# A turned copy of the diagonal block's inverse, made by ScalarE, for VectorE's second block product

### What does this kernel compute?

```python
def step(S, xs):
    qc, kc, vc, bc = xs
    kb = kc * bc[:, None]
    A = jnp.tril(kb @ kc.T, -1)
    U = solve_triangular(eye + A, vc * bc[:, None] - kb @ S, lower=True)
    o = qc @ S + jnp.tril(qc @ kc.T) @ U
    return (S + kc.T @ U, o)
...
x = x + _L0_attn_a_ref(_layernorm(x, axis=-1), ...)
x = x + _L0_ffn_ref(_layernorm(x, axis=-1), ...)
x = x + _L0_attn_b_ref(_layernorm(x, axis=-1), ...)
x = x + _L0_ffn_ref(_layernorm(x, axis=-1), ...)
```

### Which lines change?

Once row 15 of the diagonal blocks is done, ScalarE copies the lower right 16x16 block of the inverses with its two axes swapped into `t_low`, in space that the row steps no longer use. The four multiplies of the second block product read this copy, whose innermost axis is contiguous, in place of the block itself, whose innermost axis has a stride of 32 elements. Two semaphores go with it: `d_diag` (VectorE has ended row 15) and `d_low` (the copy is made).

```diff
+        t_low = prod_all[:, SUB * SUB:2 * SUB * SUB].rearrange("p (i l) -> p i l", i=SUB)
...
         B_SECOND = (16, 18, 22, 25, 26, 28, 29, 32)
+        B_LOW = 20
...
-                    marks["row"] = ch.mark(ve.tensor_reduce(diagonal_blocks(t_p, i, "row out"), prod[:, :, 0:i, 0:i], AXX, ALU.add))
+                    ins = ve.tensor_reduce(diagonal_blocks(t_p, i, "row out"), prod[:, :, 0:i, 0:i], AXX, ALU.add)
+                    if i < SUB - 1:
+                        marks["row"] = ch.mark(ins)
+                    else:
+                        ins.then_inc(s("d_diag"), 1)
...
-                    ch.wait(marks["row"])
+                    if k == 0:
+                        ve.wait_ge(s("d_diag"), g + 1)
+                    else:
+                        ch.wait(marks["row"])
...
                     ch.wait(marks["row"])
+                    ve.wait_ge(s("d_low"), g + 1)
                     marks["prod"] = ch.mark(ve.tensor_tensor(
                         prod2[:, 0:4 * SUB * n].rearrange("p (m i l) -> p m i l", m=SUB, i=4),
-                        bc(t_p[:, SUB:SUB + n, SUB + r0:SUB + r0 + 4].rearrange("p l i -> p i l"), 1, SUB),
+                        bc(t_low[:, r0:r0 + 4, 0:n], 1, SUB),
                         bc(corner[:, :, 0:n], 2, 4), ALU.mult))
...
+            def turned_low(g, t):
+                if t == B_LOW:
+                    act.wait_ge(s("d_diag"), g + 1)
+                    act.wait_ge(s("d_inv"), g)
+                    act.copy(t_low[:, :, :], t_p[:, SUB:C, SUB:C].rearrange("p l i -> p i l")).then_inc(s("d_low"), 1)
...
                     if 0 <= i + 1 < B:
+                        turned_low(i + 1, t)
                         apply(i + 1, 0, t)
```

### What did one profiled run look like?

One profiled execution on the slowest core, in us unless ns is written; L12 is line 12 of the kernel. 1 busy time (PEld: TensorE's weight loads), 2 busy tenths in 40 slices (PEclk: granted clock), 3 DMA queues, 4 the chain that ended last, 5 costly groups with the idle time before them and its releaser, 6 DMA issues.

```text
span 1388.4 us, 33048 instructions
## 1 busy us (share of the span) xinstructions
PE 992.2 (71%) x11963; PEld 727.7 (52%) x11963; DVE 1099.2 (79%) x3207; ACT 718.3 (52%) x1534; POOL 788.6 (57%) x670
## 2 busy tenths in 40 slices
PE   5547768678786555699999945655554599999960
PEld 2214455445555444588878832333333388878850
DVE  1487899989989885699788845898988689788845
ACT  3444354452534121567777736665664467777740
POOL 3332157666665516567777651267777747777650
PEclk9777769596876656699999976776676699999985
DMA  5101001111111102369788831112111659778839
GB/s 136 47 23 45 29 27 58 38 47 44 64 59 32 56 3 103 124 236 296 266 271 288 277 116 61 60 61 69 37 39 43 216 194 301 252 269 285 282 106 350
DMA packets 78624, 184.32 MB, mean 133 GB/s; under 512 B 16735, under 2 KB 44826, under 8 KB 68224
## 3 DMA queue, kind: packets, MB, share of 16 engines
q1 hardware_dynamic: 51280, 142.04, 30.7%
q0 software_dynamic: 17280, 35.70, 7.3%
q10 hardware_dynamic: 9904, 4.49, 1.2%
HBM read 131.20 MB, written 52.79 MB: 133 GB/s over the span
## 4 chain that ended last, share of the span: by engine, by line
PE 29%; DVE 27%; POOL 16%; issue 13%; ACT 7%; DMA 5%; SPq 1%; POOLq 0%; DVEq 0%; ACTq 0%
POOL xs L651 6%; POOL res L701 6%; PE ps L1605 5%; DMA res<-orow,idt 2%; POOL rn L634 2%; PE ps L1825 2%; PE ps L1827 2%; PE ps L1826 2%; PE ps L1837 2%; PE ps L1839 2%; PE ps L1838 2%; DVE prod L828 2%; DVE t_p L832 1%; PE ps L1643 1%; ACT ysc L1282 1%
## 5 line engine op out<-in xcount | busy, mean ns | idle before, releaser
L701 POOL DMA_INDIRECT res<-orow,idt x284 | 295.6, 1041 | 128.5 <-issue 79.8
L651 POOL DMA_INDIRECT xs<-ysc,slot_u x256 | 282.0, 1102 | 132.5 <-issue 72.8
L1140 DVE TENSOR_TENSOR hidl<-hidf,hidh 128x512 fp32r<-128x512 f32 (+1 forms) x320 | 198.5, 637 | 18.4 <-ACT hidh L1467 12.8
L1465 ACT ACTIVATE hidf<-ps,wb 128x512 f32<-128x512 f32 (+1 forms) x320 | 198.8, 656 | 4.7 <-PE ps L1827 3.9
L1825 PE MATMUL ps<-yTh,wb 128*128 128x512 f32 (+1 forms) x320 | 127.0, 397 | 0.0
L1837 PE MATMUL ps<-hidh,wb 128*128 128x512 f32 (+1 forms) x320 | 124.7, 390 | 0.0
L1826 PE MATMUL ps<-yTl,wb 128*128 128x512 f32 (+1 forms) x320 | 119.6, 374 | 0.0
L1827 PE MATMUL ps<-yTh,wb 128*128 128x512 f32 (+1 forms) x320 | 119.6, 374 | 0.0
L1839 PE MATMUL ps<-hidh,wb 128*128 128x512 f32 (+1 forms) x320 | 117.8, 368 | 0.0
L1838 PE MATMUL ps<-hidl,wb 128*128 128x512 f32 (+1 forms) x320 | 117.4, 367 | 0.0
L1475 ACT ACTIVATE out_t<-ps,wb 128x512 f32<-128x512 f32 (+1 forms) x80 | 51.4, 642 | 116.3 <-PE ps L1839 116.3
(11 more groups left out here) (265 smaller groups left out, 2550.5 us busy)
## 6 DMA issues: line engine op xcount, KB each, us to landing
wb<-wblob SPq DMA_DIRECT2D x80, 1032.0 KB, 6.3
xt<-xs SPq DMA_DIRECT2D x62, 288.0 KB
wblob<-hl SPq DMA_DIRECT2D x16, 512.0 KB
fin<-res SPq DMA_DIRECT2D x14, 512.0 KB, 10.6
hidf<-res SPq DMA_DIRECT2D x10, 512.0 KB, 4.1
res<-orow,idt POOLq DMA_INDIRECT x284
xs<-ysc,slot_u POOLq DMA_INDIRECT x256, 2.5
rs<-res SPq DMA_DIRECT2D x8, 512.0 KB, 4.5
```

The lines of the kernel that those rows point to most:

```text
L651: pool.indirect_dma_start(xs[:, :], bass.IndirectOffsetOnAxis(slot_u[:, g % 2, k, n:n + 1], 0), ysc[:, g % 2, n, :], None).then_inc(s(f"mo ...
L701: pool.indirect_dma_start(res[m][:, :], bass.IndirectOffsetOnAxis(idt[:, t % IR, j:j + 1], 0), orow[:, t % OR, j, :], None, bounds_check=2 ...
L1140: ve.tensor_tensor(hidl[:, t % 2, c, 0:n], hidf[:, t % 2, c, 0:n], hidh[:, t % 2, c, 0:n].bitcast(F32), ALU.subtract)\
L1465: ins = act.activation(hidf[:, t % 2, c, 0:n], ps[:, c, 0:n], ACT.Gelu_apprx_tanh, bias=b_col)
```

### How fast was the old version?

| what | value |
|---|---|
| time, median of 3 runs | 1388.56 us (1386.71 to 1389.43) |
| span of the profiled execution | 1388.4 us |
| VectorE (DVE) busy, whole span | 1099.2 us, 79% |
| VectorE busy from 240 to 300 us | 54.61 of 60 us |
| TensorE (PE) / ScalarE (ACT) busy, 240 to 300 us | 44.31 / 26.64 us |
| second block product's multiply (L848), first and last start | 94.7 and 509.2 us, 32 in all |
| L848, 512 and 768 elements, mean | 1040 and 1458 ns |
| first block product's multiply (L837), 512 and 768 elements, mean | 684 and 951 ns |
| ScalarE's copy of 256 elements from PSUM (L1365), one at 266.34 us | 0.37 us |

### What did the forecast say?

VectorE was taken to bound the kernel mostly, busy 54.61 of 60 us of a round. Of 1.73 us saved a group, 0.87 count (0.17 and 0.70), about 7 us in all: 1381.5 us, range 1376 to 1387 us.

### What happened to the run time?

Run time stayed within half a per cent, down by 0.46%.

| kernel | median | executions | ratio to before, 95% interval |
|---|---|---|---|
| before | 1386.24 us | 12 (1382.7 to 1389.43) | |
| with the change | 1380.39 us | 12 (1376.31 to 1385.37) | 0.9954 (0.9942 to 0.9967) |

By the medians the change is worth 5.85 us; the interval of the ratio corresponds to 4.6 to 8.0 us. The two profiled executions have spans of 1388.4 and 1376.6 us, 11.8 us apart. That is more than the medians are apart, because the profile of before is a slow one among its executions and that of after a quick one. So totals are taken from the timed executions here, and the traces serve for single stretches.

What follows compares the result with a forecast made beforehand.

Steps and rivals of the forecast that it cites:

- The durations: Second block product's four multiplies: each falls to the first product's time, saving 1.73 us a group, 13.9 us in 8 groups.
- The copy: ScalarE's added copy: some 0.4 to 0.6 us, fitting into the 1.22 us that ScalarE waits in that slot.
- The prediction's way to a slower end: ScalarE late at its slot in some rounds, VectorE waiting some 2 us a group: about 1397 us; chance of slower 0.08.
- The pieces of 512 and 768 elements: Ahead of the update of S where VectorE waits 1.27 us for TensorE: their 0.87 us only lengthen that wait.
- The pieces of 256 and 1024 elements: Ahead of an unwaiting update of S, and before TensorE's 0.97 us idle: 0.17 and 0.70 us a group count.
- place decide: Experiments' theory on the four multiplies: each piece's place decides whether its saving counts; 256 and 1024 alone, 5 to 7 us faster.
- every microsecond count alike: Experiments' rival, all VectorE work: place does not matter, each microsecond saved counts 0.42; either half 2.9 us faster; no chance given.

### Why was the prediction right in its time, and wrong in two of its terms?

**The main cause.** The kernel is 5.85 us faster because VectorE's multiplies of the second block product no longer read one operand with a step of 32 elements. With everything kept but that read, the kernel took 1385.70 us beside 1386.73 us before, which is no difference; with it, 1380.39 beside 1386.24 us. The product is made in four pieces for each of 8 groups of tokens; the multiplies of 256, 512, 768 and 1024 elements went from 584, 1040, 1458 and 1918 ns to 418, 692, 958 and 1216 ns, 13.7 us in all. Less than half of it shows in the time. The traces show two places where it was lost, both waits of VectorE for TensorE: ahead of the update of the state S behind the pieces of 512 and 768 elements, in five rounds of the schedule from 5.33 to 9.07 us in sum, and ahead of `vp`, the values that the next update of S takes in, behind the first group, from 3.76 to 5.04 us. They do not account for all of it.

**The durations: right.** The prediction let each piece fall to the time of the first block product's piece of the same size (418, 684, 951 and 1218 ns). It did, within 8 ns. (By these figures the saving it forecast is 13.8 us in 8 groups; it had 13.9.) From 256 to 1024 elements the old multiply costs (1918 - 584) / 768 = 1.74 ns more for each element, the new one (1216 - 418) / 768 = 1.04 ns. The Trainium skill, "Vector Engine (DVE) Microarchitecture Reference", section 5.2, has, for 32-bit integers, 1.73 ns per column for one source that hops at every element and 1.054 ns with all three operands contiguous; its hop is 4 KiB and the one here 128 bytes, and the traces agree with both figures.

**The copy: right, if a little dearer.** It was expected at 0.4 to 0.6 us in ScalarE's idle time. It takes 0.65 us on the mean, in a wait of 1.22 us of which 0.69 are left. The copy alone moved the time by nothing that can be measured, and the same copy four slots later gave 1380.31 us. The prediction's way to a slower end, VectorE standing some 2 us a group for the copy, did not come: the trace of the change has no wait of VectorE for it.

**The pieces of 512 and 768 elements, 0.85 us a group: this term failed.** The prediction read one round, saw VectorE wait 1.27 us for TensorE's convolution right behind them, and set their saving to nothing in all eight groups. With these two pieces alone on the copy the kernel was 3.2 us faster (1.5 to 4.9). In the five rounds with a convolution there the reading of that wait holds: it took up some 2.6 to 3.4 of 4.25 us. But in the last two groups the convolutions of later groups have run out, no wait stands there, and from one update of S to the next it takes 6.21 in place of 7.03 us. And in the first of the five rounds VectorE's waits ahead of the products of the Gram matrices, later in the same round, fell from 3.06 to 0.92 us with these two pieces short. The prediction looked at neither. (Of the 5.4 us for which VectorE was idle in the 60 us it read, and which it put down to TensorE, 3.9 us are listed as such waits.)

**The pieces of 256 and 1024 elements, 0.87 us a group: this term was too large.** The prediction counted them in full in all eight groups, 7.0 us. Alone they gave 3.6 us (1.1 to 6.0). In the middle of the schedule the reading fits the trace: the idle time of 0.97 us that TensorE had ahead of the matmuls that read the turned inverse shrank to 0.28, by the 0.70 us of the piece of 1024. (The row names no engine that ended this idle time; but the turning ended at 284.24 us and the matmuls began at 284.33.) What failed is the first group. There the saving reached TensorE: with these two pieces on the copy its next convolution began 15.55 us after the group's multiply of 256 elements, in place of 16.33. But the convolution itself took 4.96 us in place of 4.25, and 5.47 with all four pieces on the copy, and VectorE's wait for the `vp` behind it grew from 3.76 to 4.50 and 5.04 us. That is 0.7 of the 3.4 us by which this term was too large; the rest is not located, and the interval of 1.1 to 6.0 us leaves room for most of it.

**The time came out by luck.** About 7 us were predicted, 1381.5 us; 5.85 were measured, 1380.39 us against a median of before that had come down to 1386.24 with more executions. One term of the sum was too small by some 3 us and the other too large by some 3, and the two errors cancel.

**Does place decide, or does every microsecond count alike?** When the multiplies of 256 and 1024 were carried out twice, 1.64 us a group, the kernel became some 12 us slower than the change, nearly all that was added; those of 512 and 768 carried out twice, with as much, cost some 9 us, although in five rounds their added time vanished in the wait ahead of S (13.0 to 3.3 us). Adding work found new waits, 2.8 us for GpSimd and 3.5 us ahead of the products of the Gram matrices. So place decides what a single wait takes up, but the sum over a round did not follow from one wait; and by the times alone, the two halves of the change, 3.2 and 3.6 us for 6.8 and 7.0 us saved, could as well count alike.

**What stays open.** By the waits read here the change should give 13.7 - 3.7 - 1.3 + 2.1 = 10.8 us, and in the two traces the stretch from the first multiply of 256 elements to the delta rule's last update of x is indeed 11.0 us shorter (468.5 to 457.6 us). The timed executions give 5.85 us with an upper end of 8.0. So some 3 to 6 us that the traces show as won are missing in the timed executions, and where they go is not located.

### What carries over to other kernels?

A wait that takes up a saving must be looked up in every round of a schedule, at its two ends above all: here the wait behind the same instruction was 1.3 us in the middle, absent in the last two groups, and another, of 3.8 us, stood behind the first. A shorter wait elsewhere in the same round can give the saving back. An operand that VectorE reads with a step, many times over, is worth one turned copy on an engine that is idle: 0.65 us of ScalarE bought 1.7 us of VectorE here, of which less than half showed in the time. But the saving on the busiest engine is only an upper bound, and profiles of single executions, 11.8 us apart here where the medians are 5.85 apart, do not measure what is left of it.

### What did the runs show of the hardware beyond that?

ScalarE may pay for such a read as well: its copy of 256 elements with the turn takes 652 ns on the mean, its copy of 256 elements from PSUM without it 372 ns. The two also read from different memories, so what the turn alone costs is not shown.

The sooner VectorE was through with the first group, the longer TensorE's next two convolutions took, eight matmuls each: the one behind the first group and the one ahead of the update of S in the next round. The traces of all eight kernels agree in this. The stretch runs from the multiply of 256 elements to the turning of the inverse:

| kernels | stretch, us | first convolution, us (granted clock) | second, us (granted clock) |
|---|---|---|---|
| before; strided read kept; change with two multiplies twice (two kernels) | 8.48 to 8.57 | 4.25 to 4.39 (0.84 to 0.87) | 5.19 to 5.26 (0.70 to 0.71) |
| copy for 512 and 768 alone; for 256 and 1024 alone | 7.68; 7.69 | 4.79; 4.96 (0.77; 0.74) | 5.47; 5.55 (0.67; 0.66) |
| the change; the change with the copy four slots later | 6.85; 6.85 | 5.47; 5.40 (0.67; 0.68) | 5.80; 5.77 (0.63; 0.63) |

The windows of the kernel with the change around the wait for `vp` and around the second convolution, and those that answer to them in the kernel before (each engine's busy us, then granted clock, DMA share, GB/s):

```profile
112.00:121.00 9.00, 8.42 (x80) 3.85 (x80) 3.76 (x9) 2.27 (x9) 0.00 (x0) 0.82 0.27 89
152.00:158.00 6.00, 6.00 (x41) 2.46 (x42) 4.00 (x8) 1.09 (x3) 2.44 (x1) 0.64 0.01 3
```

```profile
111.00:120.00 9.00, 8.42 (x116) 4.07 (x114) 4.36 (x11) 3.16 (x14) 0.00 (x0) 0.93 0.26 87
150.00:156.00 6.00, 5.91 (x92) 2.87 (x94) 5.31 (x10) 1.50 (x3) 1.31 (x1) 0.74 0.01 3
```

In the 7.85 us from the start of the turning to the first of these convolutions the granted clock was 0.50 before, with each half of the change and with all of it: the lower of TensorE's two levels, 1.2 and 2.4 GHz. TensorE then ran the convolution at that level for a larger share of the time, the sooner it came. That the earlier end of VectorE's work goes with the slower convolution is shown over eight kernels; why the clock did not rise as soon is not.
